# A graph network of two layers: the shared row of two neighbouring groups by a load instead of a matmul, and layer 0's preparation in another order

## The edit

The last row of a window (partition 127 of `zrow`) is no longer a sum of this group: it holds the shared row, which SyncE loads back from `acc` once the store of the group before has landed. `place` has the number of partition 127 set to 0 by a mask, so one matmul puts both together; the `carry` matmul and its one-hot go. A group may now use 15 slots of a tile. SyncE's order becomes store, loads of the next group, load of the shared row. In both layers `place` stands behind the first pair. In layer 0 the two additions of the dots become one reduction (as in layer 1), and the one-hot and its product with y stand behind the fourth pair, around that reduction.

```diff
-        self.dots = 3 if n == 0 else 2
+        self.dots = 2
...
-        zrow = sb("zrow", [P, ZW])
+        zrow = sb("zrow", [P, 2, ZW])
...
                 sp.wait_ge(e["zsum"], g.times(1, 1))
                 sp.sem_inc(e["tick"], 1)
-                if g.has(-1):
-                    sp.wait_ge(e["stored"], g.times(16, 0))
-                    sp.sem_inc(e["tick"], 1)
                 sp.dma_start(acc_dram[L.n][bass.ds(row, P), :], zsum[:, g.b, :]).then_inc(e["stored"], 16)
+
+            def load_carry(g):
+
+                row = sp.value_load(bases[0:1, g.at()], min_val=0, max_val=N_NODES)
+                sp.wait_ge(e["stored"], g.times(16, 0))
+                sp.sem_inc(e["tick"], 1)
+                sp.dma_start(zrow[P - 1:P, g.b % 2, :], acc_dram[L.n][bass.ds(row, 1), :]).then_inc(e["carried"], 16)
...
                     sp.wait_ge(e["prods"], g.times(PAIRS, -PAIRS * (UNROLL - 1)))
                     sp.sem_inc(e["tick"], 1)
+                if g.j is not None or g.c >= STORE_LAG:
+                    store(g.plus(-STORE_LAG))
                 load_group(sp, L, g.at(), b, e["loaded"][b], e["ea_in"][b])
+                if g.j is None and g.c == 0:
+                    sp.dma_start(zrow[P - 1:P, 0, :], zeros[P - 1:P, 0:ZW]).then_inc(e["carried"], 16)
+                if g.j is not None or g.c >= STORE_LAG:
+                    load_carry(g.plus(1 - STORE_LAG))
...
-                if g.j is not None or g.c >= STORE_LAG:
-                    store(g.plus(-STORE_LAG))
...
-                nc.scalar.activation(zrow[:, :], z_ps[:, 0:ZW], ACT.Copy).then_inc(e["z"], 1)
+                nc.scalar.activation(zrow[0:P - 1, g.b % 2, :], z_ps[0:P - 1, 0:ZW], ACT.Copy).then_inc(e["z"], 1)
...
                 pe.wait_ge(e["z"], g.times(1, 1))
-                last = mm(z_ps[:, 0:ZW], place[:, g.b, :], zrow[:, :], True, not g.has(-1))
-                if g.has(-1):
-                    last = mm(z_ps[:, 0:ZW], carry[:, g.b, :], zsum[:, (g.b - 1) % UNROLL, :], False, True)
-                last.then_inc(e["combined"], 1)
+                pe.wait_ge(e["carried"], g.times(16, 16))
+                mm(z_ps[:, 0:ZW], place[:, g.b, :], zrow[:, g.b % 2, :]).then_inc(e["combined"], 1)
...
-                    step(nc.vector.scalar_tensor_tensor(out=slot_col[:, :], in0=ints[:, b, 3 * TILES:NI],
+                    step(nc.vector.scalar_tensor_tensor(out=slot_first[:, :], in0=ints[:, b, 3 * TILES:NI],
                                                         scalar=c_(C_PMOD, 1), in1=window, op0=ALU.add, op1=ALU.subtract))
-                    step(nc.vector.scalar_tensor_tensor(out=carry[:, b, 0:1], in0=window, scalar=c_(C_PART, 1),
-                                                        in1=window_before, op0=ALU.subtract, op1=ALU.is_equal))
+                    own(2)
+                    step(nc.vector.tensor_tensor(slot_col[:, :], slot_first[:, :], mask[:, :], ALU.mult))
+                    own(3)
+                    step(nc.vector.tensor_scalar(place[:, b, :], c_(C_SLOT, P), slot_col[:, 0:1], None, ALU.is_equal))
+                elif part == 1:
                     own(1)
...
-                    own(2)
-                    step(nc.vector.tensor_scalar(place[:, b, :], c_(C_SLOT, P), slot_col[:, 0:1], None, ALU.is_equal))
...
-                    add = sum_xyz if not L.deep else sum_xy if k == 1 else sum_z
-                    add(dots[:, g.b % 2]).then_inc(e["dots"], 1)
+                    sum_xyz(dots[:, g.b % 2]).then_inc(e["dots"], 1)
...
-                        if q < 2:
-                            prep(after, q)
-                        else:
-                            dot(after, q - 2)
+                        if q == 0:
+                            prep(after, 0)
+                        if q == 0 and not L.deep:
+                            prep(after, 1)
+                        if q == 1 and not L.deep:
+                            prep(after, 2)
+                        if q == 2:
+                            dot(after, 0)
                         if q == 3 and L.deep:
-                            dot(after, 2)
+                            prep(after, 1)
+                        if q == 3:
+                            dot(after, 1)
+                        if q == 3 and L.deep:
+                            prep(after, 2)
```

More of the change, by code:

```diff
@@ L60 @@
 PREP = 6
-SPAN_STEPS = 15
+SPAN_STEPS = 16
 PAIR = 2
@@ L215, in turns @@
 def turns(deep):
-    order = ["l1", "h1"] + (["l2", "h2"] if deep else []) + ["gy", "gd1", "gd2"]
+    order = ["l1", "h1"] + (["l2", "h2"] if deep else []) + ["gy", "dots"]
     for q in range(PAIRS):
@@ L279, in build @@
         rel = sb("rel", [P, TILES])
+        slot_first = sb("slot_first", [P, 1])
         slot_col = sb("slot_col", [P, 1])
         place = sb("place", [P, UNROLL, P])
-        carry = sb("carry", [P, UNROLL, P])
+        mask = sb("mask", [P, 1])
         zA1, zA2, zB = (sb(n, [P, P]) for n in ("zA1", "zA2", "zB"))
-        zrow = sb("zrow", [P, ZW])
+        zrow = sb("zrow", [P, 2, ZW])
         zsum = sb("zsum", [P, UNROLL, ZW])
@@ L348, in build @@
                 "l1", "h1", "l2", "h2", "w", "prods", "scattered", "evac_b", "evac", "prep", "dots",
-                "projected", "z", "combined", "zsum", "stored", "tick", "done", "y",
+                "projected", "z", "combined", "zsum", "stored", "carried", "tick", "done", "y",
                 "turn", "g_gathered", "added", "acc_zeroed")}
@@ L433, in edge_sp @@
                 store(G(None, c))
+                if c + 1 < GROUPS:
+                    load_carry(G(None, c + 1))
             sp.wait_ge(e["stored"], 16 * GROUPS)
@@ L748, in edge_act_general @@
                     turn(f"z{t}")
-                    nc.scalar.activation(zrow[:, :], z_ps[:, 0:ZW], ACT.Copy).then_inc(e["turn"], 1)
+                    nc.scalar.activation(zrow[:, 0, :], z_ps[:, 0:ZW], ACT.Copy).then_inc(e["turn"], 1)
                     turn(f"zsum{t}")
@@ L961, in edge_pe_general @@
                         turn(f"combine{t}")
-                        mm(z_ps[:, 0:ZW], place[:, 0, :], zrow[:, :]).then_inc(e["turn"], 1)
+                        mm(z_ps[:, 0:ZW], place[:, 0, :], zrow[:, 0, :]).then_inc(e["turn"], 1)
             def one(blk):
@@ L1007, in vector_times_y @@
                 y[:, :, 0:3].unsqueeze(3).to_broadcast([P, TILES, 3, MV]), ALU.mult)
-        def sum_xy(out):
-            return nc.vector.tensor_tensor(out, gy[:, :, 0:MV], gy[:, :, MV:2 * MV], ALU.add)
         def sum_xyz(out):
             return nc.vector.tensor_reduce(out, gy[:, :, :].rearrange("p t (c u) -> p t u c", c=3), AXX, ALU.add)
-        def sum_z(out):
-            return nc.vector.tensor_tensor(out, out, gy[:, :, 2 * MV:DV], ALU.add)
         def pair_products(out, w, rows, dot):
@@ L1124, in prep @@
                         dve.wait_ge(e["combined"], g.times(1, -(UNROLL - 1)))
-                    window, window_before = (
-                        (bases[:, (g.c + k):(g.c + k) + 1] if g.j is None else bases[:, bass.ds(g.j * UNROLL + (g.c + k), 1)])
-                        for k in (0, -1 if g.has(-1) else 0))
+                    window = bases[:, g.c:g.c + 1] if g.j is None else bases[:, bass.ds(g.j * UNROLL + g.c, 1)]
                     step(nc.vector.tensor_tensor(rel[:, :], ints[:, b, TILES:2 * TILES],
                                                  ints[:, b, 2 * TILES:3 * TILES], ALU.subtract))
-                    step(nc.vector.scalar_tensor_tensor(out=slot_col[:, :], in0=ints[:, b, 3 * TILES:NI],
+                    step(nc.vector.scalar_tensor_tensor(out=slot_first[:, :], in0=ints[:, b, 3 * TILES:NI],
                                                         scalar=c_(C_PMOD, 1), in1=window, op0=ALU.add, op1=ALU.subtract))
-                    step(nc.vector.scalar_tensor_tensor(out=carry[:, b, 0:1], in0=window, scalar=c_(C_PART, 1),
-                                                        in1=window_before, op0=ALU.subtract, op1=ALU.is_equal))
+                    own(2)
[3 more added lines that the diff above has]
+                elif part == 1:
                     own(1)
@@ L1140, in prep @@
                         slots.unsqueeze(1).to_broadcast([P, TILES, SLOTS]), ALU.is_equal))
-                    own(2)
-                    step(nc.vector.tensor_scalar(place[:, b, :], c_(C_SLOT, P), slot_col[:, 0:1], None, ALU.is_equal))
                 else:
-                    own(4)
+                    own(5)
                     step(nc.vector.tensor_tensor(
@@ L1188, in edge_dve @@
             first = G(None, 0)
-            prep(first, 0)
-            prep(first, 1)
+            for part in range(3):
+                prep(first, part)
             for k in range(L.dots):
@@ L1218, in edge_dve_general @@
                 done(vector_times_y(gath[:, 0], ysb[:, 0]))
[L1219 to L1222, removed]
+                turn("dots")
+                done(sum_xyz(dots[:, 0]))
                 for q in range(PAIRS):
@@ L1303, in _ @@
```

(4 more changed lines are left out.)

## What the kernel has to compute

```python
h = gelu(edge_scalar_attr @ Wfc1 / sqrt(8)); h = gelu(h @ Wfc2 / sqrt(64))   # layer 0; layer 1 has one hidden layer (silu)
w = h @ Wfc3 / sqrt(64); w0, w1, w2, w3 = split(w, [64, 64, 32, 32])
gs, gv = f_s[edge_src], f_v[edge_src]
mid0 = w0 * gs * y0[:, None]
mid1 = w3 * einsum('euc,ec->eu', gv, y1) / sqrt(3)        # the "dots": sum over c = x, y, z
mid2 = (w1 * gs)[:, :, None] * y1[:, None, :]
mid3 = w2[:, :, None] * gv * y0[:, None, None]
sums = segment_sum(x, edge_dst) / sqrt(num_neighbours)    # of each mid
# then a matmul with Wl2_s, Wl2_v, the node's own term, and a layernorm
```

## Baseline

| what | value |
| --- | --- |
| time, median of 3 runs | 4145.15 us (4144.17 to 4149.9) |
| the profiled execution | 4154.4 us, span 4152.6 us |
| busy share of the span: PE, POOL, DVE, ACT | 95%, 73%, 67%, 41% |
| chain that ended last: PE, POOL, issue | 57%, 25%, 11% |
| 200 to 2000 us (layer 0): PE busy, granted clock | 1794.07 of 1800 us, 1.00 |
| 2300 to 4000 us (layer 1): PE busy, granted clock | 1607.58 of 1700 us, 0.93 |
| last gather of layer 0 starts, first of layer 1 | 2101.91 us, 2147.66 us |

### One profiled run, no edit

The page is one execution under the profiler, slowest core; times in us unless marked ns, Lnnn a source line. Parts: engine busy times, 40 slices in busy tenths (PEclk is TensorE's granted clock), DMA queues, the critical chain, the costliest instruction groups (busy, mean ns, idle before and its releaser), DMA issues.

```text
span 4152.6 us, 87575 instructions
## 1 busy us (share of the span) xinstructions
PE 3955.1 (95%) x21614; PEld 2937.1 (71%) x21614; DVE 2774.5 (67%) x9237; ACT 1690.6 (41%) x4698; POOL 3045.2 (73%) x3154
## 2 busy tenths in 40 slices
PE   6899999999999999999979999999999999999997
PEld 4677777777777777777757777777677777676675
DVE  3566666677776767676746666666676666676675
ACT  4244444444444444444433333333333333333333
POOL 3777777777777777777747777777777777777774
PEclk9899999999999999999979998999998998999988
DMA  8533333333333333333323333333333333333332
GB/s 269 157 88 93 88 93 89 91 89 91 90 92 92 88 93 88 93 90 91 90 64 87 91 92 90 93 89 93 93 89 93 90 92 89 93 92 90 92 90 67
DMA packets 388406, 396.95 MB, mean 96 GB/s; under 512 B 187200, under 2 KB 320960, under 8 KB 388352
## 3 DMA queue, kind: packets, MB, share of 16 engines
q0 software_dynamic: 150528, 257.10, 25.5%
q1 hardware_dynamic: 220976, 112.64, 10.8%
q10 hardware_dynamic: 16848, 26.60, 1.7%
HBM read 331.60 MB, written 64.43 MB: 95 GB/s over the span
## 4 chain that ended last, share of the span: by engine, by line
PE 57%; POOL 25%; issue 11%; DMA 3%; DVE 2%; ACT 1%; POOLq 0%; ACTq 0%; DVEq 0%; SPq 0%
PE bank L798 57%; POOL gath L495 25%; DMA gath<-f,ints 2%; DMA xT<-in_xT 0%; DVE dots L1013 0%; ACT two L773 0%; DVE prod L1027 0%; DVE prod L1021 0%; DMA f<-two 0%; PE bank L820 0%; DVE prod L1024 0%; PE bank L821 0%; DMA ysb<-in_y 0%; DVE stats L1062 0%; ACT xn L597 0%
## 5 line engine op out<-in xcount | busy, mean ns | idle before, releaser
L495 POOL DMA_INDIRECT gath<-f,ints x3136 | 3009.2, 960 | 1002.8 <-issue 964.3
L798 PEld LDWEIGHTS bank<-sel,prod 128*128 128x128 f32 x12544 | 1697.6, 198 | 649.1 <-DVE prod L1027 207.9
L798 PE MATMUL bank<-sel,prod 128*128 128x64 f32 x12544 | 1653.7, 277 | 133.5 <-DVE prod L1027 113.3
L798 PE MATMUL bank<-weights,h 128*128 128x384 f32 x3136 | 1398.6, 529 | 0.0
L1021 DVE TENSOR_TENSOR prod<-bank,gath 128x256 f32<-128x256 f32 x1568 | 663.1, 423 | 725.6 <-PE bank L798 700.1
L798 PEld LDWEIGHTS bank<-weights,h 128*128 128x128 f32 x3136 | 515.9, 197 | 361.8 <-issue 240.9
L674 ACT ACTIVATE zsum<-bank 128x161 f32<-128x161 f32 x392 | 120.0, 306 | 1123.0 <-PE bank L798 1083.1
L1024 DVE TENSOR_TENSOR prod<-bank,gath 128x192 f32<-128x192 f32 x1568 | 544.3, 347 | 0.0
L579 ACT ACTIVATE h<-bank 128x512 f32<-128x512 f32 x588 | 351.2, 597 | 429.3 <-PE bank L798 421.0
L798 PE MATMUL bank<-ea,weights 32*128 32x512 f32 x784 | 452.3, 657 | 8.3 <-DMA ea<-in_ea 4.6
L572 ACT ACTIVATE zA<-bank 64x128 f32<-64x128 f32 x1568 | 427.6, 273 | 23.2
(11 more groups left out here) (82 smaller groups left out, 2817.3 us busy)
## 6 DMA issues: line engine op xcount, KB each, us to landing
gath<-f,ints POOLq DMA_INDIRECT x3136
acc<-zsum SPq DMA_DIRECT2D x392, 80.5 KB
rows_in<-acc SPq DMA_DIRECT2D x98, 161.0 KB, 3.1
ea<-in_ea SPq DMA_DIRECT2D x196, 64.0 KB
xn<-in_x SPq DMA_DIRECT2D x14, 560.0 KB, 4.8
f<-two ACTq DMA_DIRECT2D x14, 560.0 KB, 5.5
base<-base SPq DMA_DIRECT2D x14, 560.0 KB
xT<-base SPq DMA_DIRECT2D x49, 160.0 KB, 3.2
```

The source lines that it names most:

```text
L495: nc.gpsimd.indirect_dma_start(g_out, None, f_dram[l][:, :], bass.IndirectOffsetOnAxis(ap=idx, axis=0)).then_inc(done, 16)
L798: return nc.tensor.matmul(out, lhsT, rhs, start=start, stop=stop)
```

## Forecast, written ahead of the run

The prediction took GpSimd's back-to-back gathers to set the pace, not TensorE. From 4145 us it took 30 us for shorter layer 0 gathers and added 7 for collisions and layer ends: about 4122 us, range 4106 to 4150 us.

## On the chip

The kernel needs nearly the same time, 0.27% more.

The changed kernel takes 4159.21 us (median of 12 runs, 4151.51 to 4165.06), the kernel before 4148.20 us in the same comparison: a ratio of 1.0027, with a 95% interval from 1.0019 to 1.0034. TensorE does lose its work (21614 to 20834 matmuls on the page), and the time goes up.

A forecast was written before the change was run, and what follows sets the result against it.

The forecast's parts named there:

- The pace: Both layers: GpSimd's gathers and the 0.3 us between them fill the 500 us; the carry matmul leaves without shortening the path.
- if the reduction brings layer 0 there, 19 ns x 1568 gathers = 30 us go: Layer 0's gathers: one reduction for two sums may bring them to layer 1's 949 ns, saving 30 us.
- VectorE has idle time for it: Layer 0: one-hot and product move before the next group's first pair; TensorE reaches that scatter later, VectorE has idle time.
- for collisions that stay, with the place operation above all: Gathers: some 3 us taken off the gain for remaining collisions, mainly with place.
- the forecast's sum: Whole kernel: 4145 - 30 + 7, so about 4122 us.
- The long gather of 1.09 us: Layer 0, kernel before: a gather said to have the second sum, 0.42 us, inside it.
- The ends of the layers: Layer ends: some 4 us taken off because the last combine now waits for a store and a load.
- The rival for a slower end: Combine, zsum, store, load round: estimated 8 us; at 10.3 us it exceeds a group's 10 us, about 4220 us; slower 0.12.
- The 1.7 us and the 4.3 us: New combine round: about 1.7 us of work and issue; 4.3 us landings if small transfers queue behind the group's loads.

## Looking back

### Why the prediction was wrong

The prediction said 4122 us (4106 to 4150), faster; the change measured 4159.2 us, slower by 0.27%.

**The main cause.** In layer 0 the change moves the product of the one-hot with y, a VectorE operation with both operands in SBUF, behind the fourth pair of products. There it lengthens many more gathers (91 in place of 18), each by the time from the gather's start to the product's end less about 0.13 us, 0.35 us on the mean. Since GpSimd's gathers set the pace back to back, that goes straight into the time. In the traces the product lengthens layer 0's gathers by 32.0 us, in place of 8.0 us before, `gy` (the gathered rows times y) by 8.5 in place of 1.5 us; the 18.2 us of the two sums that the reduction replaces are gone, and the rest fell by 2.4 us. That is 10.4 us more in all, and the kernel took 11.0 us more. With the order of layer 0 alone undone the product's share was 15.3 us and the kernel took 4130.2 us, 29 us less than with the whole change and 0.45% less than the kernel before.

**The pace was read rightly.** The prediction said that gathers set the time and that taking a matmul away gives nothing. With the load of the shared row alone, and two matmul passes fewer for each group, the kernel took 4151.9 us against 4149.7 us. In layer 1, where 0.8 to 1.8 us in all lengthen gathers, their stretch takes 1961.0 us in two kernels with the carry matmul and 1960.7 to 1961.4 us in three without it.

**Two steps failed.** One is "if the reduction brings layer 0 there, 19 ns x 1568 gathers = 30 us go". It took all of layer 0's excess over layer 1's 949 ns for the two sums'. Of the 34.8 us by which gathers were lengthened before, the sums had 18.2; the product, the one-hot and the operation on the nodes' own rows had most of the rest. And the share of the sums does not simply go: with the reduction alone the kernel took 4149.3 us, no less than before, because the product, not moved at all, then met 92 gathers in place of 18 and lengthened them by 30.1 us. What sets layer 0 apart is not one operation but that several of its VectorE operations read two operands from SBUF: before, the sums (18.2 us), the product (8.0), the one-hot (3.9) and `gy` (1.5). In layer 1 one reduction with a single input stands for the sums, and the others read one operand from PSUM; in layer 1 of the six traces that have it so, none of these four lengthens a gather by more than 0.02 us.

The other step is the price of the move. The prediction said of the one-hot and its product that "VectorE has idle time for it": it counted them as VectorE's time only, never against the gathers. It took 3 us off the gain "for collisions that stay, with the place operation above all", and named the wrong operation: in the changed kernel `place` lengthens gathers by 0.1 us and the product by 32.0 us.

That the kernel with the order undone came to 4130.2 us, near the forecast, does not bear out the forecast's sum: its product still lengthened gathers by 15.3 us, half of what it did with the reduction alone, by how it happened to fall among them.

**A row was misread on the way.** The long gather of 1.09 us at 1006.50 was put down to the second sum, which lies inside it. The holder is the first sum, which began before the gather; the timeline of the kernel before has it at

```profile
1006.36 0.41 DVE L1010 TENSOR_TENSOR dots<-gy 128x256 f32<-128x256 f32 x1
```

It ended at 1006.77, 0.27 us after the gather began. The second sum, at 1006.81, began inside its gather, as `gy` at 1004.06 did, and in layer 0 of the seven traces the 1129 gathers into which `gy` began up to 0.2 us after their start are longer by 0.009 us at most. Read so, the trace of before shows the product lengthening gathers too (8.0 us, 18 gathers), and so that moving it could cost; how much it would cost, it does not show.

**The ends of the layers** were given about 4 us, and cost about that. From the last gather of layer 0 to the first of layer 1 the three kernels without the load took 43.9 to 44.8 us, the four with it 45.8 to 49.9 us. In the profiled execution of the change TensorE's clock was granted at half (0.50) from 2070 to 2083 us, close before the end of layer 0. By windows, the granted clock (PEclk) in the column before the last two:

```profile
2058.00:2069.00 11.00, 11.00 (x58) 7.43 (x57) 8.05 (x29) 4.46 (x14) 8.25 (x10) 1.00 0.32 82
2070.00:2083.00 13.00, 13.00 (x43) 9.98 (x44) 5.18 (x16) 0.90 (x2) 9.87 (x11) 0.50 0.25 64
2084.00:2100.00 16.00, 15.97 (x92) 11.67 (x92) 10.15 (x36) 9.39 (x23) 12.34 (x13) 1.00 0.42 110
```

Just before, TensorE had waited 0.72 us for a product. Whether this is part of the 49.9 us is not shown: with the order of layer 0 undone the clock was at full in the 45 us ahead of the last gather, and the stretch still took 48.4 us. These 4 us and the 10.4 us of lengthening are together more than the 11.0 us measured; each is read from one execution, and executions of the kernel before lie between 4142.5 and 4153.8 us.

**The rival for a slower end**, the round of combine, store, load and combine growing longer than a group, did not come about: the store at 1003.01 is followed by the load of the row at 1005.97, no combine shows a wait for it, and layer 1's gathers keep to 946 ns. The 1.7 us and the 4.3 us in the sums of that round were the author's estimates; no run shows them, and the page of the changed kernel gives no landing for the store or for the load. The time ended on the slower side for another reason than the one that was named.

What stays open: why an operation moves against the gathers as it does. Behind the same second pair the product lengthens gathers by 8.0 us in the kernel before, 21.0 us with the load alone, 30.1 us with the reduction alone and 15.3 us with both, and behind the fourth pair by 24.9 us with the new order alone and 32.0 us with the whole change. The runs show this, but nothing here foretells it.

### What to carry to other kernels

Where GpSimd's gathers follow one another without a wait, here 0.3 us apart, look for gathers that are longer than the others and for the VectorE operation that was already in progress when they began; the cost is the rest of that operation, less 0.13 us here. What the runs show to help is one operand from PSUM (the other way round: layer 1's product with y moved from PSUM to SBUF cost 21.0 us), or a start just after the gather's (0.05 us after it, 0.006 us were left); taking one away handed its place to another here (the sums' 18.2 us went, and the product's 8.0 us became 30.1). When operations are moved to relieve engines that do not set the pace, count them first against the engine that does.

### What the runs showed of the hardware that was not expected

How long a gather is held goes with where the product begins. Over the seven traces, layer 0's product (0.68 us, both operands in SBUF) by its start relative to a gather's start (each row takes 0.025 us on either side), with the gather's time beyond 0.947 us and the number of cases; beside it layer 1's product with y from PSUM, in the six traces that have it:

| product begins, us from the gather's start | it ends, us from the gather's start | gather longer by, y in SBUF | gather longer by, y in PSUM |
| --- | --- | --- | --- |
| -0.60 | 0.09 | -0.001 (173) | -0.001 (61) |
| -0.40 | 0.27 | 0.144 (48) | 0.000 (30) |
| -0.30 | 0.38 | 0.252 (98) | -0.001 (84) |
| -0.20 | 0.49 | 0.360 (14) | -0.001 (42) |
| -0.10 | 0.58 | 0.454 (66) | -0.001 (33) |
| -0.05 | 0.65 | 0.507 (56) | -0.001 (48) |
| +0.05 | 0.74 | 0.006 (15) | -0.001 (26) |
| +0.10 | 0.79 | -0.001 (73) | 0.000 (43) |

So in these rows a gather whose start falls into the product with y in SBUF is longer by the time from its start to the product's end, less about 0.13 us, and a product that begins 0.05 or 0.10 us after the gather costs it 0.006 us at most on the mean. `gy` with y from SBUF shows the same in layer 0, up to 0.78 us, but in four cases of five it begins within 0.2 us after a gather's start and so costs little. The reduction, with one SBUF input, begins 0.05 to 0.85 us ahead of a gather in 498 cases in layer 0 of the four traces that have it there, and no such gather is longer by more than 0.01 us.

The hold works the other way too, but briefly. When the product begins almost together with the gather, from 0.027 us before its start to 0.023 us after, it can lose: 55 products with both operands in SBUF took 0.70 to 0.75 us in place of 0.68, all ended 0.72 to 0.73 us after the gather's start, and their gathers were not longer (by 0.001 us at most). So there VectorE waited some 0.02 to 0.07 us, and not for the gather's 0.95 us. With y from PSUM no product that begins there took more than 0.68 us.
